# Bilinear pairs on eight cores: weights held still, samples in rows of 256, sums as selector products

## The diff under test

The whole tower now works on all 256 samples at once, with the samples along the free dimension. `x_t` holds four fields (a "quad", 4 x 32 entries) on the partitions. A step holds a 32x128 piece of `w` still (one field against the four fields of a quad) and moves the 256 samples of one field, for one or two quads; its four possible fields lie on four different quarters of PE's rows. VectorE multiplies a step's result by `x_t` itself, and one selector product of 32 columns for each step adds up the 32 entries of each pair; `pick` puts the sums of consecutive steps into different quarters of PE's columns, straight in the tower's orientation, so that no product has to be turned. Of the sums, 768 places lie in four fills of one PSUM bank, which ScalarE saves. The lookup of the small tables becomes whole: for each of 8 residues a one-hot (VectorE, 24 in all) and four products of 32 columns that accumulate in PSUM, with no pick and fold. The gathers go field by field with both tiles of a field in turn; the last quad's are transposed in two halves. The tower runs once, at the end. The fixed orders of the three engines are written out.

```diff
--- before.py
+++ after.py
+TRING = 5
+HRING = 8
+PRING = 12
...
+HALVES = (NQ - 1,)
+SLOTS = 32
+FILLS = 3
...
+    PE = ("cast*2 look*8 step*1 cast*1 step*2 look*8 step*4 sum*1 look*1 sum*1 tr*1 look*7 sum*1 step*5 sum*5",
+          "tr*1 step*7 sum*6 step*5 sum*4 step*3 sum*4 step*6 tr*1 sum*2 step*4 sum*9 step*4 sum*4 step*3 h1*1",
+          "tr*1 step*5 sum*4 step*2 sum*1 step*4 sum*4 step*3 sum*7 h1*1 tr*1 step*7 sum*4 step*3 sum*2 step*4",
+          "sum*8 step*3 sum*4 step*1 tr*1 sum*4 step*4 h1*1 step*4 h1*1 step*4 sum*8 step*4 tr*1 sum*5 step*5",
+          "tr*1 step*4 sum*4 step*4 sum*6 step*6 sum*7 step*4 sum*10 h1*3")
+    DVE = ("hot*10 mult*1 hot*2 mult*1 hot*1 mult*1 hot*7 mult*3 hot*2 mult*1 hot*2 mult*108",)
+    ACT = ("ids*2 stack*1 ids*1 stack*5 zsave*1 stack*2 zsave*1 stack*3 zsave*2",)
...
+        for q in range(NQ):
+            rows = [(0, 1), (2, 3)] if q in HALVES else [tuple(range(QUAD))]
+            for part in rows:
+                rounds = -(-(q + 1) // 2)
+                for p in range(rounds):
+                    for r in part:
+                        last = q if r < QUAD - 1 else q - 1
+                        bs = [b for b in (2 * p, 2 * p + 1) if b <= last]
+                        if bs:
+                            steps.append(Step(q, r, bs))
+            if q in HALVES:
+                mine = [s for s in steps if s.q == q]
+                late = [s for s in mine if q in s.bs and s.r < 2]
+                steps = [s for s in steps if s.q != q] + [s for s in mine if s not in late] + late
+        self.steps = steps
+        self.ns = len(steps)
...
-                t, x = divmod(k, NFG)
-                f = NFG - 1 - x
+                f, t = divmod(k, TILES)
...
+                if what == "ids":
+                    q, = n
+                    act.wait_ge(cast_made, q + 1)
+                    for x in range(2):
+                        bank = (plan.slot["cast", q] + x) % TRING
+                        i = act.copy(ids_all[0:LROWS, q, x * BANK:(x + 1) * BANK], t_ps[0:LROWS, bank, :])
+                    i.then_inc(ids_spread, 1)
+                elif what == "stack":
+                    q, part = n
+                    if q < LQ:
+                        act.wait_ge(look_made, NLOOK[q, EACH[q] - 1] + 1)
+                        act.copy(x_t[:, q, :], t_ps[:, plan.slot["look", q, 0], 0:B]).then_inc(stacked, 1)
+                    else:
+                        act.wait_ge(tr_made, number["tr", q, part])
+                        lo, hi = (part * 2 * E, (part + 1) * 2 * E) if q in HALVES else (0, P)
+                        act.copy(x_t[lo:hi, q, :], t_ps[lo:hi, plan.slot["tr", q, part], 0:B]).then_inc(stacked, 1)
...
+                    f, = n
+                    act.wait_ge(summed, plan.fill_last[f] + 1)
+                    n = BANK if f < FILLS else B
+                    act.copy(zt[:, 2 * f:2 * f + n // B, :].rearrange("p c b -> p (c b)"),
+                             z_ps[:, 0:n]).then_inc(z_saved, 1)
...
+                if what == "hot":
+                    q, c = n
+                    k = NLOOK[q, c]
+                    if c == 0:
+                        dve.wait_ge(ids_spread, q + 1)
+                    if k >= HRING:
+                        dve.wait_ge(look_made, k - HRING + 1)
+                    dve.tensor_scalar(hot[0:LROWS, k % HRING, :], ids_all[0:LROWS, q, :],
+                                      ramp[0:LROWS, RAMP[EACH[q]] + c:RAMP[EACH[q]] + c + 1],
                                       None, ALU.is_equal).then_inc(hot_done, 1)
...
+                    k, = n
+                    s = steps[k]
+                    wait_stack(dve, s.q, plan.part_of(s.q, QUAD - 1 if s.q in s.bs else s.r))
+                    dve.wait_ge(t_ready, k + 1)
+                    if k >= PRING:
+                        dve.wait_ge(summed, k - PRING + 1)
+                    dve.tensor_tensor(prod[:, k % PRING, 0:s.n * B], t_ps[:, plan.slot["step", k], 0:s.n * B],
+                                      x_t[:, s.bs[0]:s.bs[0] + s.n, :].rearrange("p q b -> p (q b)"),
+                                      ALU.mult).then_inc(prod_done, 1)
...
+            def layer1(rows, weights, first, end):
+                for m in range(M1):
+                    i = pe.matmul(h1_ps[:, m // 2, m % 2 * B:(m % 2 + 1) * B], weights[:, m * P:(m + 1) * P], rows,
+                                  start=first and m % 2 == 0, stop=end and m % 2 == 1)
+                    if end and m % 2 == 1:
+                        i.then_inc(h1_made, 1)
...
+                    q, c = n
+                    if c == 0:
+                        pe.wait_ge(look_in[q], 16)
+                        wait_banks(("look", q, 0))
+                    k = NLOOK[q, c]
+                    pe.wait_ge(hot_done, k + 1)
+                    for x in range(QUAD):
+                        i = pe.matmul(t_ps[x * E:(x + 1) * E, plan.slot["look", q, c], 0:B],
+                                      look[q][0:LROWS, x, c * E:(c + 1) * E],
+                                      hot[0:LROWS, k % HRING, x * B:(x + 1) * B], start=c == 0, stop=c == EACH[q] - 1)
+                    i.then_inc(look_made, 1)
...
-                    pe.matmul(side_ps[0:fields * E, 0:P], emb[t][:, f * E:(f + fields) * E], ident[:, :],
-                              start=True, stop=True, is_transpose=True).then_inc(stack_tr, 1)
+                    for t in range(TILES):
+                        i = pe.matmul(t_ps[0:hi * E, plan.slot["tr", q, part], t * P:(t + 1) * P],
+                                      emb[t][:, a:a + hi * E], ident[:, :], start=True, stop=True, is_transpose=True)
+                    i.then_inc(tr_made, 1)
...
-                    for x, (i, a, cols) in enumerate(r.runs()):
-                        row = i % QUADS * E
-                        m = pe.matmul(t_ps[:, plan.slot["step", g], x * BANK:x * BANK + cols],
-                                      x_t[row:row + E, t, i // QUADS, :], w[row:row + E, a:a + cols],
-                                      start=True, stop=True)
-                    m.then_inc(t_ready, 1)
+                    a = s.r * E
+                    for x, col in enumerate(s.cols):
+                        i = pe.matmul(t_ps[:, plan.slot["step", k], x * B:(x + 1) * B],
+                                      w[a:a + E, col:col + P], x_t[a:a + E, s.q, :], start=True, stop=True)
+                    i.then_inc(t_ready, 1)
...
-                    m = pe.matmul(sum_ps[0:n, k % SUMS, :], blk_view(k)[:, e, 0:n], ident[:, :],
-                                  start=(e == 0), stop=(e == E - 1), is_transpose=True)
+                    k, = n
+                    s = steps[k]
+                    pe.wait_ge(prod_done, k + 1)
+                    f = s.z[-1][0] // SLOTS
+                    if f:
+                        pe.wait_ge(z_saved, f)
+                    for x, (slot, half) in enumerate(s.z):
+                        g, j = slot % QUAD, slot // QUAD % (SLOTS // QUAD) * QUAD
+                        key = slot // SLOTS, g
+                        lo, n = (0, 2 * B) if half is None else (half * B, B)
+                        i = pe.matmul(z_ps[g * E:(g + 1) * E, lo:lo + n], pick[:, E - QUAD - j:2 * E - QUAD - j],
+                                      prod[:, k % PRING, x * B:x * B + n],
+                                      start=plan.z_first[key] == (k, x), stop=plan.z_last[key] == (k, x))
+                    i.then_inc(summed, 1)
...
+                        layer1(dense_t[:, :], w1_dense, True, False)
+                    pe.wait_ge(z_saved, c // 2 + 1)
+                    layer1(zt[:, c, :], w1[:, c, :], False, c == plan.chunks - 1)
...
+    pick = np.zeros((P, 2 * E - QUAD), np.float32)
+    for k in range(P):
+        pick[k, E - QUAD + k // E] = 1.0
```

More of the change, by code:

```diff
@@ L16 @@
 from contextlib import ExitStack
-from itertools import zip_longest
 import numpy as np
@@ L39 @@
 H1, H2 = 512, 256
-DIN = NPAIR + DENSE
 BANK = 512
-RUN = BANK // E
 M1, M2 = H1 // P, H2 // P
[L44 to L49, removed]
+QUAD = P // E
+NQ = NF // QUAD
+TRING = 5
+HRING = 8
+PRING = 12
 LANES = 2
-SMALL = (4, 9, 10, 14, 16, 23, 27, 32, 33, 35, 38, 39)
-FIELDS = [f for f in range(NF) if f not in SMALL] + list(SMALL)
-NL = len(SMALL)
+LROWS = 125
+SMALL = (((4, 9, 10, 14), 8), ((16, 23, 27, 32), 8), ((33, 35, 38, 39), 8))
+LQ = len(SMALL)
+NL = LQ * QUAD
@@ L105 @@
-class Plan:
[L111 to L148, removed]
+FIELDS = [f for fields, _ in SMALL for f in fields]
@@ new lines, with __init__ @@
+FIELDS += [f for f in range(NF) if f not in FIELDS]
+EACH = [each for _, each in SMALL]
+KINDS = sorted(set(EACH))
+LOOKS = [(q, c) for q in range(LQ) for c in range(EACH[q])]
+NLOOK = {what: k for k, what in enumerate(LOOKS)}
+RAMP = {each: sum(x for x in KINDS if x < each) for each in KINDS}
+HALVES = (NQ - 1,)
+SLOTS = 32
+FILLS = 3
+class Step:
+    def __init__(self, q, r, bs):
+        self.q, self.r, self.bs = q, r, bs
```

(288 more changed lines are left out.)

616 lines of the change are left out of this document (72 added, 544 removed).

## The computation

```python
e = stack([tbl_f[ids[:, f]] for f in range(40)], axis=1)     # (2048, 40, 32), one table for each field
iidx, jidx = triu_indices(40, k=1)                           # 780 pairs of fields
z = einsum('bpd,pde,bpe->bp', e[:, iidx], bilinear_matrices, e[:, jidx])
h = concatenate([z, dense_ctx], axis=1)                      # 780 + 16 columns
h = maximum(h @ W_top1 + b_top1, 0)                          # 512
h = maximum(h @ W_top2 + b_top2, 0)                          # 256
y = h @ W_top3                                               # (2048, 1)
```

## Where the time went without the edit

| | before |
|---|---|
| median of 3 runs | 161.94 us (160.56 to 164.3) |
| the profiled execution: time, span of its slowest core | 161.67 us, 159.9 us |
| spans of its 8 cores | 151.7 to 159.9 us |
| PE busy | 142.8 us (89%) |
| VectorE busy | 92.3 us (58%) |
| ScalarE busy | 35.7 us (22%) |
| GpSimd (issue of the gathers) busy | 53.3 us (33%) |

### Its profile

One profiled execution on the slowest core, in us unless ns is written; L12 is line 12 of the kernel. 1 busy time (PEld: TensorE's weight loads), 2 busy tenths in 40 slices (PEclk: granted clock), 3 DMA queues, 4 the chain that ended last, 5 costly groups with the idle time before them and its releaser, 6 DMA issues.

```text
span 159.9 us, 2385 instructions; the slowest of 8 cores (151.7 to 159.9 us)
## 1 busy us (share of the span) xinstructions
PE 142.8 (89%) x874; PEld 100.1 (63%) x874; DVE 92.3 (58%) x111; ACT 35.7 (22%) x202; POOL 53.3 (33%) x60
## 2 busy tenths in 40 slices
PE   2995969897999991799999999999897899999994
PEld 2763646663667660567667857878563276688993
DVE  1534490969886983073669967473541677559010
ACT  3000120122011000102128531211187310380021
POOL 0504224724453422446353744473544000000000
PEclk9999985589569999557999999999999689999999
DMA  2955432230332794000000001000100000000000
GB/s 30 208 171 175 142 124 29 70 90 12 90 90 36 195 312 90 28 12 8 8 12 10 8 8 16 4 14 10 13 6 12 2 4 0 0 0 4 0 0 0
DMA packets 6373, 8.18 MB, mean 51 GB/s; under 512 B 2361, under 2 KB 3911, under 8 KB 6362
## 3 DMA queue, kind: packets, MB, share of 16 engines
q1 hardware_dynamic: 4278, 7.04, 15.7%
q0 software_dynamic: 1792, 0.92, 4.1%
q10 hardware_dynamic: 292, 0.07, 0.2%
HBM read 8.03 MB, written 0.00 MB: 50 GB/s over the span
## 4 chain that ended last, share of the span: by engine, by line
PE 53%; DMA 32%; issue 6%; POOL 3%; ACT 3%; another core or an unknown queue 2%; DVE 1%; SPq 0%; POOLq 0%
DMA emb<-in_tbl,idx 29%; PE t_ps L931 20%; PE sum_ps L853 16%; PE side_ps L964 5%; PE t_ps L863 4%; PE side_ps L915 3%; POOL emb L649 3%; DMA idx<-in_ids 2%; PE side_ps L968 1%; PE t_ps L1017 1%; PE t_ps L901 1%; ACT prod_d L690 1%; ACT x_t L666 1%; DVE prod_blk L829 1%
## 5 line engine op out<-in xcount | busy, mean ns | idle before, releaser
L649 POOL DMA_INDIRECT emb<-in_tbl,idx x56 | 53.1, 947 | 68.6 <-DMA emb<-in_tbl,idx 56.2
L829 DVE TENSOR_TENSOR prod_blk<-t_ps,emb_e 128x768 f32<-128x768 f32 (+10 forms) x64 | 49.9, 819 | 30.7 <-PE t_ps L931 28.5
L931 PE MATMUL t_ps<-w,x_t 32*128 32x384 f32 (+12 forms) x304 | 50.2, 532 | 2.4 <-DVE prod_blk L829 1.9
L853 PE MATMUL sum_ps<-ident,prod_blk 128*128 128x128 f32 x320 | 44.7, 293 | 0.0
L853 PEld LDWEIGHTS sum_ps<-ident,prod_blk 128*128 128x128 f32 x320 | 38.4, 151 | 10.0 <-issue 8.7
L931 PEld LDWEIGHTS t_ps<-w,x_t 32*128 32x128 f32 x304 | 21.9, 206 | 17.1 <-issue 13.0
L901 PE MATMUL t_ps<-look,hot 125*128 125x256 f32 x48 | 19.0, 563 | 3.2 <-DMA look<-in_tbl_look 1.9
L901 PEld LDWEIGHTS t_ps<-look,hot 125*128 125x128 f32 x48 | 13.1, 287 | 8.0 <-DMA look<-in_tbl_look 3.3
L673 ACT COPY emb_e<-emb 128x128 f32<-128x128 f32 (+1 forms) x22 | 8.4, 420 | 37.8 <-DVE emb L796 23.1
L829 DVE TENSOR_TENSOR prod_d<-t_ps,emb 128x640 f32<-128x640 f32 (+2 forms) x12 | 11.0, 931 | 6.7 <-PE t_ps L931 4.3
L690 ACT ACTIVATE prod_d<-prod_d 128x32 f32<-128x32 f32 x66 | 14.1, 218 | 2.7 <-DVE prod_d L829 1.9
(11 more groups left out here) (37 smaller groups left out, 40.0 us busy)
## 6 DMA issues: line engine op xcount, KB each, us to landing
w<-in_w_quads SPq DMA_DIRECT2D x10, 320.0 KB, 10.2
look<-in_tbl_look SPq DMA_DIRECT2D x3, 500.0 KB
w<-in_w SPq DMA_DIRECT2D x5, 256.0 KB
emb<-in_tbl,idx POOLq DMA_INDIRECT x56
w<-in_W_top SPq DMA_DIRECT2D x1, 512.0 KB
w<-in_w SPq DMA_DIRECT2D x1, 212.0 KB
w<-in_w SPq DMA_DIRECT2D x1, 100.0 KB
ident<-in_ident ACTq DMA_DIRECT2D x1, 64.0 KB, 1.9
```

The costliest lines, as they stand in the source:

```text
L649: pool.indirect_dma_start(out=emb[t][:, f * E:(f + 1) * E], out_offset=None, in_=tables[f], in_offset=bass.IndirectOffsetOnAxis(ap=idx[t][ ...
L829: dve.tensor_tensor(dst, tv, xj, ALU.mult).then_inc(prod_done, 1)
L853: m = pe.matmul(sum_ps[0:n, k % SUMS, :], blk_view(k)[:, e, 0:n], ident[:, :], start=(e == 0), stop=(e == E - 1), is_transpose=True)
L931: m = pe.matmul(t_ps[:, plan.slot["step", g], x * BANK:x * BANK + cols], x_t[row:row + E, t, i // QUADS, :], w[row:row + E, a:a + cols], s ...
```

## On the chip

New time over old: 1.125, so slower.

The changed kernel takes 180.94 us (median of 4 runs, 180.73 to 181.19) where the kernel before takes 161.58 us beside it: a ratio of 1.125, 95% interval 1.120 to 1.129. It is slower by 19.4 us. Medians here are of all runs; ratios and their intervals go by the runs in the faster of the two states in which executions of one kernel come. The profiled execution took 181.03 us, with a span of 179.2 us on its slowest core (173.9 to 179.2 us over the eight).

A forecast was written before the change was run, and what follows sets the result against it. The prediction took the gathers to bound the kernel, with PE and VectorE mostly under them: last embedding at about 118 us, 30 us behind it, a span of about 148, 150 with 1.8 us beyond it; predicted 149 us, range 138 to 162.

The forecast's parts named there:

- the overlap: PE at about 115 us and VectorE at some 95 to 105 us, neither above the gathers, would mostly run under them.
- The forecast of 149 us: Whole kernel: 149 us, range 138 to 162; faster by over 2% 0.8, within 2% 0.07, slower by over 2% 0.13.
- the last embedding, at 118 us: End of the gathers: their number and two in flight unchanged, so the last embedding is again there at about 118 us.
- 30 us of work behind it: After the last gather: steps, sums, a save, layer 1, layer 2, output and hops take 30 us, where 36 followed before.
- PE's work as a whole: PE over the whole kernel: its busy time falls to about 115 us.
- The column quarters of the selector products: 115 selector products on PE: four column quarters overlap nearly fully, about 31 us instead of 123 us one by one.
- the feared way to a slower kernel: Selector products' column quarters do not overlap: PE carries over 200 us, kernel about 215 us; slower by over 2% given 0.13.
- The sums: The 115 added selector products on PE: about 31 us if column quarters overlap nearly fully.
- the lookups: Whole small-table lookups on PE: 96 products of 256 columns cost about 13 us, where the old took 19.0.
- the steps: Steps on PE: 53,760 columns moved against 49,920, costing no more than before, less if four row quarters overlap.
- the 95 to 105 foretold: VectorE: 115 multiplies at 0.68 us and 24 one-hots at 1.28 us or less, together some 95 to 105 us.

## Looking back

### Why the prediction was wrong

**The main cause is one wait in PE's fixed order.** The first layer-1 product stands after 44 of the 115 steps in PE's order and waits for all seven pieces of the layer's weights, W_top1. The last of them are queued behind weights whose load waits for gather 42 (of 56, counted from 0). PE was done with what stood ahead at about 67.6 us and stood still for 36.4 us, until the load landed at 104.1 us. With nothing changed but a wait for each product's own piece, the kernel took 159.8 us instead of 180.9, level with the kernel before (159.9 us beside it). Two other edits, which leave that wait as it is, confirm it: with layer 1 moved to the end of PE's order the kernel took 168.55 us, and with the pieces loaded eight gathers earlier PE was released 14.4 us earlier and the span ended 12.7 us earlier.

**The step that failed is the overlap.** The prediction added up the work of PE and of VectorE, found neither above the gathers' time, and concluded that both "mostly run under them". It counted the work and did not walk through the order. The diff had all that was needed: `h1*1` in the middle of the order, the wait for 16 * `plan.chunks`, and the loads behind the gathers' semaphores. The Trainium skill's page "TensorE: Matmul & The Clock Gate" says, in "Step-by-step: what each phase is for", that the matmuls "themselves stay in program order". The trace agrees: the gathers of the seventh quad had landed by 74.8 us, when gather 32 was issued, and its transposes, next in the order, came at 111.5 us.

**Why 21 us came back and not 36.** With a wait for each piece, PE of the slowest core was idle for 23.9 us; beside the stall it had been 16.9 us (53.3 - 36.4). Of these 7.0 us more, 6.2 are waits ahead of the transposes of gathered quads (13.3 against 7.1 us). PE's busy time for the same records was 9.1 us longer (135.0 against 125.9). The stall less both, 36.4 - 7.0 - 9.1 = 20.3 us, is the difference of the two spans (179.2 and 158.9 us). The longer busy time goes with PE's granted clock. After the stall it was 1.00, the 2.4 GHz level, from 120 to 160 us; without the stall it was 0.79 from 122 to 138 us, a mixture of the 1.2 and 2.4 GHz levels. That holds for the slowest core: the other seven had 1.00 in that stretch, and the mean busy time of all eight was 129.5 against 126.1 us. What brought the clock down on that one core is not shown.

**The forecast of 149 us was also too low for the kernel without the stall**, by 10 us, and here too the overlap failed, with one term mis-sized. The prediction let the last embedding, at 118 us, set the end, with 30 us of work behind it. The 118 us has no row behind it: in the kernel before, the last gather only starts at 121.2 us. With a wait for each piece it started at 122.5 us, and landed near 125 us if it took the 2.4 us that the gather started at 105.5 us took. But it did not set the end: PE, still at work on the steps ahead, made the last transposes only at 128.6 us, with no wait before them, and 30.3 us followed. What set the end was the quad before the last (four fields, gathers 40 to 47). Its transposes came at 109.2 us, and from there PE worked with 0.2 us of idle time up to the hops of the output: 49.7 us on the slowest core, 44.5 to 46.2 us on the other seven. So the 30 us was about right, and what was missing is PE's work between that quad and the last (19.4 us, from 109.2 to 128.6 us), which does not fit under the last gathers. That the gathers hold the end of such a kernel was right in so far as they release that quad: with four in flight instead of two the last one started 12.6 us earlier, and the kernel took 151.2 us, on another chip. PE's work as a whole was put too low as well: at about 115 us, where the terms that the prediction names take it from 142.8 to 123 us (44.7 us of transposes and 6 of lookups out, 31 of sums in), and it measured 125.9 us.

**What was right.** The column quarters of the selector products do overlap: four products of 512 columns (eight records) took 0.99 us in the chain of the changed kernel, 0.25 us for each product, where one alone was estimated at 1.07 us. No run has such a product alone; all sums together took 34.7 us where 123 us were estimated one by one, 3.5 times less. The Trainium skill's page "TensorEngine Tiling (Array Packing)" gives up to 4x for a dimension of at most 32 in "Theoretical Speedup"; the 3.5 times of the trace agrees. So the feared way to a slower kernel did not happen; it was slower for another reason. The sums cost 34.7 us against 31 foretold, the lookups 14.7 against 13, the steps 46.6 us for 50.2 before, and VectorE came to 84.0 us, below the 95 to 105 foretold.

### What to carry to other kernels

When the order of an engine is fixed, walk through it wait by wait and set a time beside each: a product that needs little but waits for much holds all that stands behind it. A semaphore shared by several loads makes the first user wait for the last load; give each its own, or put the loads where nothing holds them up. And a comparison of engine sums with the slowest stream tells only how good the kernel can be: what bounds the end is, for each arrival of the stream, the work that stands behind it in the order, and that need not be greatest at the last one.

### What the runs showed that was not expected

- The same 984 records of PE cost different busy times in different orders of work: 126.1 us in the mean of eight cores with the stall, 129.5 with a wait for each piece, 138.2 with layer 1 at the end. Between the last two PE's idle time hardly differs (24.8 and 26.0 us); the longer busy time goes with a lower granted clock (0.91 and 0.66 from 67 to 104 us on the slowest cores). What sets the clock in either is not shown.
- Coming out of the stall, PE had a granted clock of 0.50, the 1.2 GHz level: the first 16 layer-1 records took 7.46 us, where 24 at the end, at 1.00, took 5.38 us.
- The one-hots from SBUF took 751 ns for 1,024 elements; the same comparison from PSUM had taken 1,277 ns. Which of the two differences, SBUF or PSUM as the source or anything else in the instruction, does this was not tried apart.
